# Row sums of a 32-head softmax by folds on GpSimd and VectorE instead of products with ones on TensorE

**Profile.** One profiled execution on the slowest core, in us unless ns is written; L12 is line 12 of the kernel. 1 busy time (PEld: TensorE's weight loads), 2 busy tenths in 40 slices (PEclk: granted clock), 3 DMA queues, 4 the chain that ended last, 5 costly groups with the idle time before them and its releaser, 6 DMA issues.

```text
span 1530.0 us, 25564 instructions
## 1 busy us (share of the span) xinstructions
PE 1384.1 (90%) x9742; PEld 865.6 (57%) x9760; DVE 912.6 (60%) x1665; ACT 766.3 (50%) x1847; POOL 456.7 (30%) x400
## 2 busy tenths in 40 slices
PE   7869999999899879999999998898997789889799
PEld 3434556555466545666667773665664545545536
DVE  7784322224578654555556688854787587676631
ACT  3452111111777566777776446457776545363230
POOL 3230000000000168786882000120742435314200
PEclk9979999999999999999999999998998898987989
DMA  8020221001200300000000100020001100000000
GB/s 256 28 83 1 67 59 34 1 0 73 92 2 2 125 0 8 7 8 8 8 7 1 76 23 1 1 83 1 2 2 72 56 0 3 3 1 3 30 0 28
DMA packets 21854, 48.12 MB, mean 31 GB/s; under 512 B 1506, under 2 KB 16995, under 8 KB 20580
## 3 DMA queue, kind: packets, MB, share of 16 engines
q1 hardware_dynamic: 21732, 46.47, 8.7%
HBM read 41.22 MB, written 5.24 MB: 30 GB/s over the span
## 4 chain that ended last, share of the span: by engine, by line
PE 68%; DVE 18%; ACT 6%; issue 4%; POOL 4%; DMA 0%; DVEq 0%; ACTq 0%; POOLq 0%
PE PS L862 49%; PE PS L1094 5%; DVE work L2568 5%; PE PS L1153 3%; PE PS L959 3%; PE PS L863 3%; ACT work L1697 2%; PE PS L876 2%; PE PS L1191 2%; DVE small L2040 1%; DVE work L2186 1%; DVE X L2547 1%; DVE work L2536 1%; POOL work L795 1%; PE PS L864 0%
## 5 line engine op out<-in xcount | busy, mean ns | idle before, releaser
L862 PE MATMUL PS<-XT,WB 128*128 128x512 f32 (+1 forms) x688 | 300.5, 595 | 5.1 <-DVE XT L2066 2.8
L862 PEld LDWEIGHTS PS<-XT,WB 128*128 128x128 f32 (+1 forms) x688 | 127.1, 191 | 149.7 <-issue 145.8
L1697 ACT ACTIVATE work<-PS,small 128x128 f32<-128x128 f32 x512 | 137.2, 415 | 45.9 <-DVE small L2371 45.8
L2261 DVE TENSOR_TENSOR work<-PS,work 128x512 f32<-128x512 f32 x48 | 33.1, 691 | 170.1 <-PE PS L862 170.1
L1625 ACT ACTIVATE work<-PS 128x512 f32<-128x512 f32 x48 | 28.7, 597 | 194.6 <-PE PS L862 194.6
L647 POOL TENSOR_SCALAR small<-small 128x4 f32<-128x4 f32 x22 | 5.0, 229 | 402.2 <-DVE small L2043 402.1
L2371 DVE TENSOR_REDUCE small<-PS 128x4 f32<-128x512 f32 x128 | 80.4, 684 | 41.4 <-PE PS L862 40.1
L862 PE MATMUL PS<-XT,WA 128*128 128x512 f32 (+2 forms) x224 | 98.4, 615 | 4.8 <-DVEq L2571 2.5
L2568 DVE SCALAR_TENSOR_TENSOR work<-PS,vec,work 128x508 f32<-128x508 f32 (+2 forms) x108 | 80.2, 742 | 14.3 <-DVE work L2568 7.2
L1094 PE MATMUL PS<-WB,work 128*128 128x256 f32 x384 | 86.9, 379 | 0.5 <-DVE work L2266 0.5
L1094 PEld LDWEIGHTS PS<-WB,work 128*128 128x128 f32 x384 | 72.8, 190 | 18.3 <-issue 7.7
(11 more groups left out here) (377 smaller groups left out, 2860.2 us busy)
## 6 DMA issues: line engine op xcount, KB each, us to landing
WB<-in_l0f SPq DMA_DIRECT2D x8, 768.0 KB, 7.6
WB<-in_l1x SPq DMA_DIRECT2D x1, 6144.0 KB, 19.2
WB<-in_l0f SPq DMA_DIRECT2D x32, 96.0 KB, 6.8
WB<-in_l2f SPq DMA_DIRECT2D x1, 3072.0 KB, 10.2
WA<-in_l3a SPq DMA_DIRECT2D x1, 2624.0 KB, 8.9
WB<-in_l3f SPq DMA_DIRECT2D x1, 2064.0 KB, 7.6
WA<-in_l1f SPq DMA_DIRECT2D x1, 2056.0 KB, 10.0
C<-in_ctx SPq DMA_DIRECT2D x2, 1024.0 KB, 7.0
```

What stands on the lines that cost most here:

```text
L862: mm = lambda o, l, r, s, e: nc.tensor.matmul(o, l, r, start=s, stop=e)
L1697: f(wk(12288 + (u % 8) * G + h * P, P), bank(j)[:, h * P:(h + 1) * P], ACT.Exp, bias=sm(704 + (u % 8) * 4 + h, 1)).then_inc(*act_step(*([j ...
L2261: v.tensor_tensor(l0f_h(m)[:, lo:lo + G], bank(j), l0f_s(m)[:, lo:lo + G], ALU.mult).then_inc(*dve_step(j))
```

**Old kernel.**

| what | value |
|---|---|
| time, median of 3 runs | 1528.91 us (1528.41 to 1533.25) |
| the profiled execution's own time | 1531.77 us |
| its span | 1530.0 us |
| TensorE busy in the span | 1384.1 us, 90% |
| VectorE busy | 912.6 us, 60% |
| ScalarE busy | 766.3 us, 50% |
| GpSimd busy | 456.7 us, 30% |
| mean granted TensorE clock | 0.946 |

**Computes.**

```python
q = (x @ Wq).reshape(B, S, H, dk).transpose(0, 2, 1, 3)      # B 8, S 128, H 32, dk 8
k = (x @ Wk).reshape(B, S, HKV, dk).transpose(0, 2, 1, 3)    # HKV 8
v = (x @ Wv).reshape(B, S, HKV, dk).transpose(0, 2, 1, 3)
q, k = _rope(q), _rope(k)
qg = q.reshape(B, HKV, G, S, dk)                             # G 4
scores = jnp.einsum('bhgqd,bhkd->bhgqk', qg, k) / jnp.sqrt(jnp.float32(dk))
mask = jnp.triu(jnp.full((S, S), jnp.finfo(jnp.float32).min, dtype=jnp.float32), 1)
attn = jax.nn.softmax(scores + mask, axis=-1)
...
```

**Modification.** In `l1a` the products with ones are left out. GpSimd adds the two halves of each head's 128 probabilities of a unit (128 to 64 columns), then again (64 to 32). VectorE reduces the remaining 32 columns of the 16 heads of four units, takes the reciprocal of the 16 sums, and copies each to eight columns. TensorE transposes this 128x128 tile into columns 128 to 255 of the bank of the next four units' products (the last one into a bank of its own, "rb"). VectorE copies the unscaled products out of their bank, and multiplies them by the inverses one step later. ScalarE waits for the first fold of a unit before it writes over that unit's probabilities. GpSimd waits for the inverses of the units before last before it writes over their folds.

```diff
 # heads_plan
+        if sums_at is None:
+            l += [("rb", x) for x in (UNITS // 4 - 1,) if (4 * x + 3) // 3 + 3 == r]
 # names
+        def fold_once(u):
+            return C[:, (u % 2) * D:(u % 2 + 1) * D]
+        def fold_twice(u, n=1):
+            return C[:, 512 + (u % 8) * P:512 + (u % 8 + n) * P]
+        def inverse_job(x):
+            return job_of[("l1a", "pv", x + 1) if x + 1 < UNITS // 4 else ("l1a", "rb", x)]
+        def inverse_spread(x):
+            return wk(17920 + (x % 2) * P, P)
 # GpSimd
+            for u in range(UNITS):
+                halves = r3(wk(12288 + (u % 8) * G, G), P)
+                pool.wait_ge(*freed(job_of[("l1a", "s", u)]))
+                nc.gpsimd.tensor_tensor(r3(fold_once(u), 64), halves[:, :, 0:64], halves[:, :, 64:P], ALU.add).then_inc(folded_once, 1)
+                pool.wait_ge(folded_once, u + 1)
+                if u >= 8:
+                    pool.wait_ge(inverse_sums, (u - 8) // 4 + 1)
+                once = r3(fold_once(u), 64)
+                nc.gpsimd.tensor_tensor(r3(fold_twice(u), 32), once[:, :, 0:32], once[:, :, 32:64], ALU.add).then_inc(folded_twice, 1)
             roots()
 # TensorE, "pv"
+                        if layer == "l1a" and x:
+                            pe.wait_ge(inverse_sums, x)
+                            nc.tensor.transpose(o[:, P:2 * P], inverse_spread(x - 1), cst("ident"))
...
-                        for part in range(2):
+                        for part in range(1 if layer == "l1a" else 2):
...
+                    elif key[0] == "rb":
+                        pe.wait_ge(inverse_sums, key[1] + 1)
+                        end(nc.tensor.transpose(o[:, P:2 * P], inverse_spread(key[1]), cst("ident")))
 # TensorE, "o"
-                            pe.wait_ge(*freed(J(layer, "pv", 4 * bp + x)))
+                            pe.wait_ge(*freed(inverse_job(4 * bp + x) if layer == "l1a" else J(layer, "pv", 4 * bp + x)))
 # ScalarE, "s"
+                            if layer == "l1a":
+                                act.wait_ge(folded_once, u - 7)
 # VectorE
+            def inverse_of(x):
+                sums, inverse = C[:, 1536:1552], C[:, 1552:1568]
+                dve.wait_ge(folded_twice, 4 * x + 4)
+                v.tensor_reduce(sums, r3(fold_twice(4 * x, 4), 32), AX.X, ALU.add).then_inc(*dve_step())
+                dve.wait_ge(*dve_last())
+                v.reciprocal(inverse, sums).then_inc(*dve_step())
+                dve.wait_ge(*dve_last())
+                if x >= 2:
+                    dve.wait_ge(*full(J("l1a", "pv", x - 1)))
+                v.tensor_copy(r3(inverse_spread(x), 8), inverse.unsqueeze(2).to_broadcast([P, 16, 8])).then_inc(inverse_sums, 1)
+            def scaled_outputs(x, j):
+                lo = (x // 4 % 2) * G + (x % 4) * P
+                dve.wait_ge(*dve_last())
+                v.tensor_tensor(XT[:, lo:lo + P], XT[:, lo:lo + P], bank(j, P, 2 * P)[:, P:2 * P], ALU.mult).then_inc(*dve_step(j))
 # VectorE, "pv" of l1a
+                            inverse_of(x)
                         dve.wait_ge(*full(j))
+                        if layer == "l1a":
+                            if bp >= 2:
+                                dve.wait_ge(*full(J(layer, "o", bp - 2)))
+                            v.tensor_copy(XT[:, lo:lo + P], bank(j, P, P)).then_inc(*dve_step())
+                            if x:
+                                scaled_outputs(x - 1, j)
+                            else:
+                                dve.wait_ge(*dve_last())
+                                dve.sem_inc(bank_free[bank_of[j]], 1)
+                            continue
+                    elif key[0] == "rb":
+                        j = J(layer, "rb", key[1])
+                        dve.wait_ge(*full(j))
+                        scaled_outputs(key[1], j)
```

More of the change, by code:

```diff
@@ L320, in build @@
         half_steps, turned, head_squares, head_roots = Handoff("half_steps"), Handoff("turned"), Handoff("head_squares"), Handoff("head_roots")
+        folded_once, folded_twice, inverse_sums = sem("folded_once"), sem("folded_twice"), sem("inverse_sums")
         sums_inverse, scaled_probs = Handoff("sums_inverse"), Handoff("scaled_probs")
```

**Predicted.** TensorE was taken to bound the stage before, VectorE most rounds after; of 13.6 us off TensorE (15.7 us lost, 2.1 us gained) about half, some 6.5 us, would show, giving 1522.5 us, range 1515 to 1531.

**After the run.** About level: a run takes 0.46% less time than it did.

| | before | changed |
|---|---|---|
| time, median | 1528.91 us (1527.4 to 1533.25, 5 runs) | 1521.89 us (1519.93 to 1525.09, 5 runs) |
| ratio | | 0.9954, 95% interval 0.9934 to 0.9975 |
| profiled execution's own time, span | 1531.77 us, 1530.0 us | 1525.09 us, 1523.3 us |
| granted TensorE clock of that execution | 0.946 | 0.948 |
| stage: start of the first score maxima to start of the last add to X | 404.96 to 517.69: 112.7 us | 404.92 to 514.52: 109.6 us |

The account below looks back on a forecast made before the run.

Parts of the forecast that it names:

- main step: In the first small-head layer's attention stage, VectorE becomes the bound in most rounds, leaving about half of 13.6 us.
- TensorE set the stage before: First small-head layer's attention stage, about 408 to 513 us: TensorE bounds it, busy 96.01 of 100 us.
- TensorE is relieved of 13.6 us: Attention stage: TensorE loses 15.7 us of products with ones and gains 16 transposes, 2.1 us in all; 13.6 us off.
- VectorE becomes the bound: Rounds with products: VectorE needs 4.4 to 5.1 us against TensorE's about 4.2 us, so it bounds most rounds.
- the multiply comes a little later at no cost: VectorE's work in the attention stage: the multiply of 0.29 us stays, a little later.
- half of the relief, 6.5 us, reaches the time: Attention stage: with VectorE the bound in most rounds, only about half of 13.6 us is gained, some 6.5 us.
- The tail does not grow: End of the attention stage: the last inverse is ready before the last product, so no time is added there.
- GpSimd keeps pace: GpSimd's folds in the attention stage: about 1.0 us a unit, 1.2 us with waits, against a unit each 1.5 us.

**Why the prediction was right in its time and wrong in its main step.**

The prediction was 1522.5 us, and 1521.89 us was measured. The mechanism it gave for losing part of the gain was not the one at work, and the number came out so close by luck: the stage that was changed gave 3.1 us, and the other 3.9 us lie elsewhere. Of 9.9 us of work taken from TensorE only these 3.1 us came off the stage, mainly because a loop of 4.94 us through the banks of PSUM lay just under TensorE's round of 5.06 us.

**That TensorE set the stage before: right only for the rounds with products.** These took 5.06 us, TensorE's own work end to end, as its rows of the kernel before show:

```profile
455.62 1.13 PE L862 MATMUL PS<-work,XN 32*128 32x512 f32 x6
456.68 1.96 PE L862 MATMUL PS<-work,WA 128*32 128x128 f32 x64
458.57 1.53 PE L959 MATMUL PS<-cst,work 128*128 128x128 f32 x12
460.15 0.59 PE L862 MATMUL PS<-causalb,identb 128*128 128x512 bf16 x2
460.68 1.13 PE L862 MATMUL PS<-work,XN 32*128 32x512 f32 x6
```

They stayed at 5.05 us when the exponentials of two units a round were shortened in the kernel before. But the same cut took 3.3 us from the rounds without products. A busy share of 96% over 100 us hid two kinds of rounds.

**That TensorE is relieved of 13.6 us: too large.** In place of 1.89 us from the start of the products to the start of the transposes of probabilities (456.68 to 458.57), a round now has 0.26 us for the transpose of the inverses and 1.01 us for the products: 0.62 us less, or 9.9 us in 16. The transpose was priced at 0.13 us, its share in a train of twelve (32.9 us for 256); alone between other work it takes 0.26 us. The products with ones were priced at 0.98 us, and gave 0.88 us. That makes TensorE's own round 4.44 us, where the prediction had 4.2 us.

**That VectorE becomes the bound: this is the step that failed.** Its series did become longer, by 0.58 us where 0.45 us was reckoned: a reduce of 0.68, a reciprocal of 0.25, copies of 0.33 and 0.28, a multiply of 0.29 us, 1.83 us against 1.25 us. But with reduce and reciprocal left out, the rounds with products stayed at 4.94 us. (The stage read 109.8 against 109.6 us: 1.65 us lost to a granted clock of 0.83 at its start, and 1.4 us gained outside these rounds.) The bound is a loop through the banks of PSUM: a round has seven jobs (the scores of three units, a product with values, the transposes of three units) for eight banks, so the next scores wait until two units' exponentials of this round have read theirs. It takes 1.68 us for scores, 0.72 us for the first maxima, 2.54 us for exponentials and hand-over, 4.94 us. With these exponentials made by one instruction of 512 columns instead of four, the stage fell from 109.6 to 103.7 us and the rounds to between 4.44 and 4.98 us. Only then did VectorE's work count in the rounds: with both cut the stage was 98.8 us, and TensorE's 4.44 us set the round. The main cause of the small gain is thus that the loop lay 0.12 us under TensorE's round: of 0.62 us taken from a round, 0.11 us showed (5.05 to 4.94 us). Putting the products with ones back, with the folds and inverses kept, gave rounds of 5.45 us: 1.01 us of work for 0.51 us of time.

The Trainium skill, in "PSUM — Partial Sum Buffer", sections "Terms" and "Specifications (TRN2)", gives eight banks of 512 float32 values a partition, and at most one bank for the output of a matmul. By that the count of bank jobs in a round can be made before any run. The loop that it closes is what the traces show, 4.94 us.

**That the multiply comes a little later at no cost: wrong once.** The third output projection now waits 0.98 us for it, since it falls into the round in which the multiply of its last four units is made. That round grew from 6.78 to 7.39 us, while the round of the first projection, with the same jobs, shrank from 6.79 to 6.17 us. With VectorE's reduce and reciprocal left out it took 6.39 us.

**That half of the relief, 6.5 us, reaches the time: a right sum from wrong parts.** The stage gave 3.1 us, about 1.9 us before its last product and 1.2 us behind it, where the last projection follows the start of that product after 2.29 us (510.23 to 512.52) in place of 3.44 us (512.18 to 515.62). The tail does not grow, as predicted; it shrinks. The other 3.9 us lie outside the stage and came with a higher granted clock, which nothing in the prediction foresaw.

**That GpSimd keeps pace: right.** It took 0.74 and 0.46 us a unit, 1.2 us against the 1.0 us forecast for the work itself, and was busy 72.64 of the 100 us from 410 to 510 us; ScalarE had no wait on it. The folds fit a line: 459 ns for 128 columns, 735 for 256 and, in the kernel before, 1287 for 512, so 2.16 ns a column on about 183 ns. The Trainium skill, in "GPSIMD Engine Reference", section "Elementwise — side-by-side cycle accounting", has 2.6 cycles an element for two inputs at 1.2 GHz; an estimate from it is 2.17 ns, and the trace agrees.

**Outside the stage.** GpSimd takes the roots for each normalisation, so these mark the same place in both traces. By them the changed kernel was 3.2 us ahead just behind the stage (519.85 and 516.68 us), 5.8 us at 812.66 and 806.90 us, and 7.7 us at 890.49 and 882.75 us. One place where it gained is the second attention, where TensorE does the same work behind an idle time of 3.2 to 3.4 us. First the kernel before, then the changed kernel:

```profile
583.67 0.39 PE L862 MATMUL PS<-causalb,identb 128*128 128x256 bf16 x1 [3.21 <-POOL work L722]
583.86 1.92 PE L1153 MATMUL PS<-work 128*128 128x256 f32 x4
```

```profile
580.51 0.28 PE L890 MATMUL PS<-causalb,identb 128*128 128x256 bf16 x1 [3.35 <-POOL work L750]
580.63 1.03 PE L1187 MATMUL PS<-work 128*128 128x256 f32 x4
```

The granted clock of the ten microseconds around these (580 to 590 us, and 577 to 587 us) is 0.66 and 1.00, that is partly at 1.2 GHz in one execution and wholly at 2.4 GHz in the other, behind nearly the same idleness. Such a fall is not tied to the kernel: the execution with VectorE's reduce and reciprocal left out had one at the same place (four products in 1.92 us behind 3.06 us of idle time), though its stage was about as long as the changed kernel's. Over the 16 runs of the kernel before that stood beside the repeat of the changed kernel, the time falls by about 970 us for each 1.0 of mean clock (900 us over the 14 runs on the other chip), so the 0.0043 by which the changed kernel's mean clock was higher in the repeat go with 4.2 us, and with the stage's 3.1 us make 7.3 us of the 7.6 us between the means. What lies beyond the stage came back in the repeat (7.0 and 8.4 us between the medians), and with VectorE's reduce and reciprocal left out (8.7 us, of which the stage gives 2.9 us). Yet the kernels with a still shorter stage had little or none of it: at stages of 103.7 and 98.8 us they were 9.2 and 15.4 us under the kernel before, where the stage alone gives 9.1 and 14.0 us. Whether the change raises the clock or met it by chance stays open; only the 3.1 us of the stage are shown to be its own.

**What to carry to other kernels.**

Beside the busy share of each engine, count the bank jobs of a round against the banks, and add up the loop from a job to the release of its bank: the gain from relieving the busiest engine ends where that loop, or the next engine, begins, and here the loop was only 0.12 us away in a round of 5.06 us. A releaser named in a list of waits is to be checked in two rounds of the timeline: a true one keeps a constant distance (2.54 us here), and one that ends after the released work has begun, as the spreading copy did, is none. Where runs scatter by more than the effect, compare the stage in the traces as well as the whole time, for the two can differ by a factor of two.

**What the runs showed of the hardware.**

A single float32 transpose of 128x128 between products took 0.26 us of TensorE's time, twice its share in a train of twelve. VectorE's spreading copy of 128 columns from 16 took 0.23 us in eight of its 16 times, 0.35 us in four and 0.50 us in four, 0.33 us in the mean, while GpSimd made its folds; what stretched it was not tried. Exponentials of 128 columns cost 0.27 us each in a train, and one of 512 columns about 0.6 us in place of 1.07 us for four.
